# Recommender tower with three interaction layers: the block-diagonal operand of layer 3 by DMA from DRAM, and its sums in four 64x64 tiles

**Profile.** How to read it: one execution, slowest core, us unless ns; L and a number is a source line. 1 busy time by engine, 2 the same in 40 slices (tenths; PEclk the granted TensorE clock), 3 DMA queues, 4 the chain that set the end, 5 groups by cost and what they waited for, 6 DMA issues and landing times.

```text
span 753.3 us, 11038 instructions
## 1 busy us (share of the span) xinstructions
PE 693.0 (92%) x4273; PEld 294.6 (39%) x4273; DVE 494.7 (66%) x468; ACT 380.1 (50%) x726; POOL 363.3 (48%) x388
## 2 busy tenths in 40 slices
PE   1368798989999999999999999999999999999987
PEld 0112233444434444444444444444444344343442
DVE  4017386876888568487888568477888557477930
ACT  1041455465555565446565655547564655545432
POOL 6777777767777472725665472715665000000000
PEclk9987899999999999999999999999999999999999
DMA  6038264656666536355665536256655545245500
GB/s 127 7 56 181 29 129 92 124 108 120 119 120 119 117 53 120 67 115 117 119 117 118 117 68 121 53 114 117 118 118 118 112 78 115 41 104 114 111 2 0
DMA packets 56578, 73.30 MB, mean 97 GB/s; under 512 B 16742, under 2 KB 23534, under 8 KB 56510
## 3 DMA queue, kind: packets, MB, share of 16 engines
q1 hardware_dynamic: 44237, 69.42, 46.1%
q0 software_dynamic: 12288, 3.17, 4.0%
HBM read 5.43 MB, written 0.01 MB: 7 GB/s over the span
## 4 chain that ended last, share of the span: by engine, by line
PE 86%; DVE 4%; ACT 3%; POOL 3%; issue 2%; SPq 1%; DMA 1%; ACTq 0%; DVEq 0%
PE acc L545 43%; PE acc L535 11%; PE misc L568 6%; PE ring L521 5%; PE ring L595 4%; PE ring L528 3%; DVE prod L437 3%; PE misc L577 3%; POOL emb L204 3%; PE misc L560 2%; PE ring L586 2%; PE misc L512 2%; PE ring L587 2%; PE misc L552 1%; SPq L186 1%
## 5 line engine op out<-in xcount | busy, mean ns | idle before, releaser
L437 DVE TENSOR_TENSOR prod<-ring,x1w 128x1024 f32<-128x1024 f32 x384 | 443.3, 1217 | 168.4 <-PE ring L521 158.3
L204 POOL DMA_INDIRECT emb<-in_table,idx x384 | 363.1, 946 | 214.7 <-issue 113.7
L545 PE MATMUL acc<-prod,w 128*64 128x512 f32 x1536 | 374.7, 606 | 6.8 <-DVE prod L437 4.6
L241 ACT ACTIVATE squares<-ring 120x1024 f32<-120x1024 f32 x96 | 98.2, 1025 | 131.8 <-PE ring L528 131.8
L545 PEld LDWEIGHTS acc<-prod,w 128*64 128x64 f32 x1536 | 95.7, 136 | 174.7 <-issue 129.8
L535 PE MATMUL acc<-squares,w 120*64 120x512 f32 x384 | 102.0, 620 | 1.2 <-ACT squares L241 1.2
L273 ACT ACTIVATE diag<-misc,own_row 128x192 f32<-128x192 f32 x256 | 83.2, 455 | 8.9 <-PE misc L552 8.9
L285 ACT ACTIVATE gram<-misc 128x416 f32<-128x416 f32 x64 | 57.8, 905 | 55.9 <-PE misc L568 54.3
L568 PEld LDWEIGHTS misc<-diag,x2t 128*64 128x64 f32 x1024 | 53.1, 135 | 36.6 <-issue 35.6
L568 PE MATMUL misc<-diag,x2t 128*64 128x104 f32 x1024 | 57.5, 253 | 0.7 <-ACT x2t L265 0.7
L232 ACT ACTIVATE x0p<-misc 48x256 fp32r<-48x256 f32 x128 | 48.4, 378 | 16.9 <-PE misc L512 15.6
(11 more groups left out here) (55 smaller groups left out, 280.5 us busy)
## 6 DMA issues: line engine op xcount, KB each, us to landing
x1w<-x SPq DMA_DIRECT2D x256, 256.0 KB, 5.3
emb<-in_table,idx POOLq DMA_INDIRECT x384, 2.4
wt<-in_wt SPq DMA_DIRECT2D x1, 512.0 KB, 5.3
w<-in_w SPq DMA_DIRECT2D x1, 384.0 KB, 4.5
w<-in_w SPq DMA_DIRECT2D x2, 192.0 KB, 5.1
wt1a<-in_wt SPq DMA_DIRECT2D x1, 256.0 KB, 5.1
idx<-in_ids SPq DMA_DIRECT2D x1, 180.0 KB, 3.3
wt1b<-in_wt SPq DMA_DIRECT2D x1, 128.0 KB, 4.2
```

Source lines behind the costliest of these rows:

```text
L204: nc.gpsimd.indirect_dma_start(out=emb[:, t % 2, f, :], out_offset=None, in_=x["tables"][f], in_offset=bass.IndirectOffsetOnAxis(ap=idx[:, ...
L241: nc.scalar.activation(squares[:, c, :], ring[b][0:ONE].rearrange("p k c -> p (k c)"), ACT.Square)\
L437: nc.vector.tensor_tensor(prod[:, (STEPS * q + s) % NZ, :], ring[n % 2].rearrange("p k c -> p (k c)"), x1w[:, q % 2, h, :], ALU.mult).then ...
L545: m = nc.tensor.matmul(acc[q % 2][H * k:H * k + H, :], w1[:, h * FGS + f, :], z[:, k * BLK:(k + 1) * BLK], start=s == 0, stop=s == STEPS - 1)
```

**Starting point.**

- time, median of 3: 755.39 us (755.38 to 755.79)
- profiled execution: time, span: 755.11 us, 753.3 us
- TensorE matmul busy: 693.0 us (92%)
- VectorE, ScalarE, GpSimd busy: 494.7, 380.1, 363.3 us
- chain that ended last: PE 86%, DVE 4%, ACT 3%, POOL 3%
- ScalarE, diagonals (L273): 83.2 us in 256
- ScalarE, copies of gram (L285): 57.8 us in 64
- TensorE, collecting x0 (L552): 19.8 us in 128
- DMA queue of SyncE, share of the 16 engines: 46.1%, 69.42 MB

**Computes.**

```python
def _cin_forward(X0, Ws):
    F_ = X0.shape[1]
    Xk = X0
    outs = []
    for W in Ws:
        H_prev = Xk.shape[1]
        Wr = W.reshape(F_, H_prev, W.shape[1])
        Xk = jnp.einsum('bfd,bhd,fho->bod', X0, Xk, Wr)
        outs.append(Xk.sum(axis=2))
    return jnp.concatenate(outs, axis=1)
...
e = jnp.stack([tbl_0[ids[:, 0]], ..., tbl_23[ids[:, 23]]], axis=1)
z = _L0_rec_ref(e, L0_rec_W0, L0_rec_W1, L0_rec_W2)
h = jnp.concatenate([z.reshape(z.shape[0], -1), dense_ctx], axis=1)
h = jnp.maximum(h @ W_top1 + b_top1, 0.0)
h = jnp.maximum(h @ W_top2 + b_top2, 0.0)
y = h @ W_top3
```

**Change tried.** Each gathered tile is turned by ScalarE to (dimension, field) order (`turn_emb`) and stored to DRAM by SyncE (`store_emb_t`). Eight DMAs for each slot (`load_diag`) read runs of 24 elements from there into `diag`, whose other elements are zeroed once. `collect_x0t` and `diagonals` are gone. Four samples share a block in place of eight, so a gram matmul has 64 rows, 64 columns and 52 moving elements, and four of them fall on different quarters of the array. `gram_of` does both parts at once and its place in the slot moves.

```diff
-CB = 128 // D
+CB = 64 // D
 G = BLK // 128
+GC = BLK // 64
...
+            def store_emb_t(t):
+
+                sp.wait_ge(emb_t_done, t + 1)
+                sp.dma_start(x0_rows[t * TB:(t + 1) * TB, :], emb_t[:, :, :].rearrange("p d f -> p (d f)")).then_inc(emb_t_stored, 16)
+
+            def load_diag(q):
+
+                sp.wait_ge(emb_t_stored, 16 * (q // 2 + 1))
+                if q < 2:
+                    sp.wait_ge(pads_zeroed, 3)
+                else:
+                    sp.wait_ge(gram_ready, q - 1)
+                rows = x0_rows[q * SB:(q + 1) * SB, :].rearrange("(c r b) (d f) -> r b d c f", r=2, b=CB, f=F)
+                for r in range(2):
+                    for b in range(CB):
+                        sp.dma_start(diag[64 * r + b:64 * r + 64:CB, q % 2, :, b, 1:1 + F], rows[r, b]).then_inc(diag_in[q % 2], 16)
+
+            store_emb_t(0)
             for p in range(SLOTS):
                 load_x1w(p)
+                if p == 1:
+                    store_emb_t(1)
+                if p % 2 == 0 and p >= 4:
+                    store_emb_t(p // 2)
+                if p >= 1:
+                    load_diag(p - 1)
+            load_diag(LAST)
...
                 if t >= 2:
                     pool.wait_ge(lo_done, t - 1)
+                    pool.wait_ge(emb_t_done, t - 1)
...
-            def diagonals(q):
...
+            def turn_emb(t):
+
+                act.wait_ge(gathered[t % 2], gathers_of(t))
+                if t >= 1:
+                    act.wait_ge(emb_t_stored, 16 * t)
+                nc.scalar.activation(emb_t[:, :, :], emb[:, t % 2].rearrange("p f d -> p d f"), copy).then_inc(emb_t_done, 1)
...
-                diagonals(q)
                 if q == 0:
                     split_hi(1)
+                    turn_emb(1)
                 if t is not None and t <= 4:
                     split_hi(t)
+                    turn_emb(t)
...
                 if q % 2 == 0 and q >= 6 and q // 2 + 2 < TILES:
                     split_hi(q // 2 + 2)
+                    turn_emb(q // 2 + 2)
...
+            act.wait_ge(gathered_most, 16 * MOST)
+            turn_emb(0)
...
-            def collect_x0t(q):
...
-            def gram_of(q, part):
+            def gram_of(q):
 
                 width = CB * GF
-                for g in range(G):
-                    for odd in range(2):
-                        m = nc.tensor.matmul(misc[part][H * odd:H * odd + H, g * width:(g + 1) * width], x2t[:, g, part, :],
-                                             diag[:, q % 2, part * G + g, :, FC * odd:FC * odd + GF], start=True, stop=True)
+                pe.wait_ge(diag_in[q % 2], diags_of(q))
+                for c in range(CH):
+                    for part in range(2):
+                        rows = slice(64 * part, 64 * part + 64)
+                        for odd in range(2):
+                            m = nc.tensor.matmul(misc[part][H * odd:H * odd + H, c * width:(c + 1) * width], x2t[rows, c % G, c // G, :],
+                                                 diag[rows, q % 2, c, :, FC * odd:FC * odd + GF], start=True, stop=True)
                 m.then_inc(gram_ready, 1)
...
                 if t is not None:
-                    pe.wait_ge(diag_done, q + 1)
-                    pe.wait_ge(x2t_copied, q)
                     turn(t)
+                elif q >= 1:
+                    gram_of(q - 1)
                 contract(q, 6)
-                if t is None and q >= 1:
-                    pe.wait_ge(x2t_copied, q)
-                    pe.wait_ge(diag_done, q + 1)
-                    gram_of(q - 1, 0)
                 contract(q, 7)
...
                 contract(q, 8)
-                if t is None and q >= 1:
-                    gram_of(q - 1, 1)
                 contract(q, 9)
...
+                if t is not None:
+                    pe.wait_ge(turn_copied, t + 1)
+                    gram_of(q - 1)
                 contract(q, 10)
```

More of the change, by code:

```diff
@@ L81, in tower @@
         wide = sb("wide", [128, FGS, 128], F32R)
-        collect = sb("collect", [128, 2, F], F32R)
         own_row = sb("own_row", [128, CB])
@@ L87, in tower @@
         parts = sb("parts", [TB, D, 64], F32R)
+        emb_t = sb("emb_t", [TB, D, F])
         x0p = sb("x0p", [128, 2, 2, BLK], F32R)
@@ L122, in tower @@
         x2_copied, x2t_ready, x2t_copied = sem("x2_copied"), sem("x2t_ready"), sem("x2t_copied")
-        x0t_ready, diag_done = sem("x0t_ready"), sem("diag_done")
+        emb_t_done, emb_t_stored = sem("emb_t_done"), sem("emb_t_stored")
+        diag_in = [sem(f"diag_in{i}") for i in range(2)]
         gram_ready, gram_copied = sem("gram_ready"), sem("gram_copied")
@@ L131, in tower, with diags_of @@
         LAST = SLOTS - 1
+        x0_rows = bass.AP(x["x0_rows"].tensor, 0, [[D * F, B], [1, D * F]])
+        def diags_of(q):
+            return 16 * 2 * CB * (q // 2 + 1)
         def gathers_of(t):
@@ L228, in copy_turned @@
                 for odd in range(2):
-                    rows = pair[64 * odd:64 * odd + TURNED].rearrange("p k (j r g b) -> p r g (k j) b", r=4, g=G, b=CB)
+                    rows = pair[64 * odd:64 * odd + TURNED].rearrange("p k (j r g b) -> p r g (k j) b", r=4, g=GC, b=CB)
                     for r in range(4):
                         cols = x0p[64 * (r % 2):64 * (r % 2) + TURNED, t % 2, r // 2, :]
-                        last = nc.scalar.activation(cols.rearrange("p (g j e b) -> p e g j b", g=G, e=2, b=CB)[:, odd],
+                        last = nc.scalar.activation(cols.rearrange("p (g j e b) -> p e g j b", g=GC, e=2, b=CB)[:, odd],
                                                     rows[:, r], copy)
@@ L263, in copy_x2t @@
                 if q >= 1:
-                    act.wait_ge(gram_ready, 2 * q)
+                    act.wait_ge(gram_ready, q)
                 nc.scalar.activation(x2t[:, :, :, :].rearrange("p g k o -> p (g k o)"), misc[1][:, :], copy).then_inc(x2t_copied, 1)
-            def diagonals(q):
[L269 to L276, removed]
+            def turn_emb(t):
[3 more added lines that the diff above has]
+                nc.scalar.activation(emb_t[:, :, :], emb[:, t % 2].rearrange("p f d -> p d f"), copy).then_inc(emb_t_done, 1)
             def copy_gram(q, part):
-                act.wait_ge(gram_ready, 2 * q + part + 1)
+                act.wait_ge(gram_ready, q + 1)
                 if q % GP == 0 and q > 0 and part == 0:
                     act.wait_ge(out2_ready, q // GP)
-                cols = G * CB
-                first = q % GP * SB + part * cols
+                first = q % GP * SB
                 nc.scalar.activation(
-                    gram[:, :, first:first + cols].rearrange("p f (c b) -> p c b f", b=CB),
-                    misc[part][:, 0:cols * GF].rearrange("p (c b f) -> p c b f", b=CB, f=GF), copy,
+                    gram[:, :, first:first + SB].rearrange("p f (c r b) -> p r c b f", r=2, b=CB)[:, part],
+                    misc[part][:, 0:CH * CB * GF].rearrange("p (c b f) -> p c b f", b=CB, f=GF), copy,
                 ).then_inc(gram_copied, 1)
@@ L354, in slot @@
                     copy_gram(q - 1, 0)
+                    copy_gram(q - 1, 1)
                 if q >= 9 and q % 8 == 1:
@@ L370, in slot @@
                     copy_gram(q - 1, 1)
[L371 to L376, removed]
+                elif sums == "plain":
+                    square(p, 2, n % 2)
+                    copy_x1(p)
                 if q >= GP and q % GP == 0:
@@ L459, in _ @@
             nc.vector.memset(mix[:, :, :], 0.0).then_inc(pads_zeroed, 1)
-            nc.vector.memset(collect[:, :, :].bitcast(F32), 0.0).then_inc(pads_zeroed, 1)
+            nc.vector.memset(diag[:, :, :, :, :], 0.0).then_inc(pads_zeroed, 1)
             for k in range(2):
@@ L481, in _ @@
                 nc.vector.tensor_copy(wide[:, f, :].rearrange("p (h f) -> p h f", f=FG),
-                                      field[:, f * FG:(f + 1) * FG].unsqueeze(1).broadcast_to([128, HG, FG]))
-            nc.vector.tensor_copy(collect[0:64, 0, :], field[0:64, 0:F])
-            nc.vector.tensor_copy(collect[64:128, 1, :], field[64:128, 0:F]).then_inc(picks_done, 1)
+                                      field[:, f * FG:(f + 1) * FG].unsqueeze(1).broadcast_to([128, HG, FG])).then_inc(picks_done, 1)
             nc.vector.tensor_reduce(own_row[:, :], ident[:, :].rearrange("p (d b) -> p b d", b=CB), AX.X, ALU.add)\
@@ L547, in contract @@
                 m.then_inc(contracted, 1)
-            def collect_x0t(q):
-                for g in range(G):
-                    m = nc.tensor.matmul(misc[0][:, g * 2 * F:(g + 1) * 2 * F], x0p[:, q // 2 % 2, q % 2, g * 128:(g + 1) * 128],
-                                         collect[:, :, :].rearrange("p k f -> p (k f)"), start=True, stop=True)
-                m.then_inc(x0t_ready, 1)
             def turn_x2(q):
@@ L633, in slot @@
                     turn_x2(q - 1)
-                if q >= GP + 1 and q % GP == 1:
```

(27 more changed lines are left out.)

**Forecast.** The prediction took TensorE, busy for 92% of the span, to bound the kernel. It summed 755 - 17 (x0 matmuls) + 154 (waits for x2) + 5 (tile 4) + 10 (clock) = 907 us, 8 times in 10 between 865 and 945.

**Outcome.** The kernel now needs 26.1% more time.

| | before | after |
|---|---|---|
| time, median | 755.38 us (754.39 to 755.79) | 951.0 us (950.01 to 956.61) |
| profiled execution: span | 753.3 us | 948.2 us |
| mean granted TensorE clock | 0.982 | 0.881 |

The changed kernel is slower: its time is 1.2607 times that of before (95% interval 1.2557 to 1.2658), 196 us more. The prediction had the direction and the wait, but 951.0 lies above its range of 865 to 945.

The account below looks back on a forecast made before the run.

Parts of the forecast that it names:

- The wait itself: ScalarE's turn_emb waits for the previous tile's store behind x1w loads; TensorE stands about 14 us 11 times (154), tile 4 about 5.
- The clock behind the pauses: TensorE's clock, falling in the pauses while it waits for x2, may cost another 10 us.
- The small diagonal loads fit into the gaps of the queue: On SyncE's DMA queue, the small loads of the diagonals were claimed to fit into gaps; no time was added for them.
- The 17 us of collecting x0 saved, gram as before: On TensorE, dropping x0 matmuls saves about 0.53 us in each of 32 slots, 17 us; gram matmuls count as no change.
- The time of one pause: In the slot shown, copy_x1 ends at 341.26 us; after loads, store, turn and copy_x2, x2 is ready near 358.5, needed at 343.85.

**Why the prediction was right in direction and too low in size.**

The main cause: a wait that was put on ScalarE. `turn_emb` turns the next tile into its only buffer, so it waits until the store of the tile before has landed. SyncE issues this store behind eight x1w loads, and those cannot start before `copy_x1`, which ScalarE finishes just ahead of `turn_emb` in the same slot. ScalarE then stands for 12 to 18 us, 12 times, 186.7 us in all, and TensorE, which bounds the kernel, waits 179.0 us behind it for x2 to be copied (3.0 us before). Given a second buffer, the changed kernel took 750.7 us in place of 951.0; with the buffer, turn, store and wait alone added to the kernel before, that one took 951.3 us in place of 755.8. So the wait is enough for the whole loss and nothing else in the change is needed.

- **The wait itself: right.** The forecast was 11 pauses of 14 us and one of 5 us, 159 us. With the store alone added to the kernel before, they were 11 of about 14.6 us and one of 7.1; TensorE waited 158.9 us more than before at the copy of x2 and 7.0 us more in layer 1. The forecast's own times give 14.65 us a pause (358.5 - 343.85), which it rounded to 14; that is 7 us over 11 pauses.
- **The clock behind the pauses: mis-sized.** "Another 10" us was written without a row under it. In each pause the granted clock falls to 0.50, 1.2 GHz, and it returns only 3.2 to 5.7 us after TensorE has gone on. The same matmuls were busy for 697.5 us with the pauses and 674.9 us without them: 22.6 us. In the kernel before with the store alone it was 30.0 us (723.0 against 693.0).
- **"The small diagonal loads fit into the gaps of the queue": the step that failed.** I counted bytes, and there the gaps are wide. SyncE's own time was left out: eight of these loads take it 6.3 to 7.2 us in the slots looked at, eight x1w loads some 11.3 us. In every second pause, 6 of the 11, the x1w loads therefore started 0.9 to 2.8 us late (at 455.15 us, 1.8 us after `copy_x1` had ended), and the pause was 16.0 to 17.8 us long. The waits at the copy of x2 came to 179.0 us in the changed kernel and to 161.9 us in the kernel before with the store alone, which has no diagonal loads: 17 us. About 10 of them are the six late starts. The other five pauses, with no late start, were still 15.3 to 15.5 us against 14.6 to 14.8; why they were some 0.6 us longer stays open. Where nothing waits for the store, the diagonal loads still cost 8 us: with two buffers, 750.7 us with them, 742.7 us without them.
- **The 17 us of collecting x0 saved, gram as before: the total about right, partly by luck.** TensorE's busy time fell by 18.1 us (693.0 to 674.9) in the kernel with two buffers. But from the start of `turn_x2` to the next contraction it saved 0.39 us a slot (0.94 to 0.55), not 0.53. And the gram matmuls, which were counted as no change, got cheaper: from their start to the next matmul a slot took two stretches of 0.74 us before and 1.09 us after, 0.39 us less. By these two slots alone, each saving would be some 12 us in 32 slots, which is an estimate; of the sum, 18 us show in the busy time. The whole kernel gained less: with two buffers and no diagonal loads it took 742.7 us against 755.8, 13 us less.
- **The time of one pause: right.** x2 was forecast 17.2 us after `copy_x1` ended and came after 17.87. In the kernel before with the store alone, the last x1w load was issued at 411.83 us and landed 6.1 us later, 15.3 us after `copy_x1` had ended at 402.62 (forecast: 14.2), and ScalarE went on at 418.46, some 0.5 us behind it (forecast: 1.5). The small differences nearly cancel. There the store was issued at 413.44, so 4.5 of the 5.0 us from its issue to ScalarE's start had passed when the last load landed.

The sum with the measured terms, from the profiled executions of before (753.3 us) and after (948.2 us): TensorE waited 176.0 us more at the copy of x2 (forecast: 154), 7.6 us more in layer 1 (5) and 6.8 us more elsewhere (none). It was busy 22.6 us more at the lower clock (10) and 18.1 us less by the change of matmuls (17). Together this is 194.9 us, the whole difference. Of the 44 us between 907 and 951, 22 are thus the length of the waits (17 of them are the difference to the kernel that has the store and no diagonal loads, the rest is mostly the rounding), 13 the clock, and the others small. With these two terms alone right, 907 would have been 942, within the range.

**What to carry to other kernels.**

For each new wait, write down when the thing waited for can be issued at the earliest, on the list of the engine that issues it. A single buffer that is stored out behind other DMAs makes its writer wait for all of those; a second buffer of 1.5 KB a partition was worth 200 us here. Small DMAs also take the time of the engine that issues them, and their bytes do not show it. And a pause of the bounding engine costs more than its length: here each of some 16 us cost about 2 us more of TensorE's time at its lower clock.

**What the runs showed of the hardware that was not expected.**

- A DMA of 12 KB, in 128 runs of 96 bytes, kept SyncE's queue busy for about 0.8 us, one of 256 KB for about 1.4 us (8 in 6.34 and in 11.28 us). A DMA 21 times as large took only 1.8 times as long to issue. And these are means: over the whole trace of the kernel after, the issue of a small one took 0.60 us in the median, that of a large one 1.43 us in the median but 0.56 us at the least, so the small one costs SyncE as much as the cheapest large one.
- Four 64x64 tiles with 52 moving elements: twice the gram instructions (2048 for 1024) were busy for 37.8 us in place of 57.5. In one slot of the kernel with two buffers, 64 of them took 1.32 us from the first start to the last end, where the kernel before took two stretches of 0.90 us with 16 in each.
